# Global attention with three buffers of probability parts, and the GpSimd LayerNorm work of each batch in pieces

## What was changed

`parts` gets a third buffer, and its reuse waits for the transpose of three heads earlier instead of two. `xn` is dropped: the result's normalization is written in place, in `bk`, and `bk` moves into the last 512 columns of `stage`. GpSimd's LayerNorm work of a batch is dealt over the slots, one root, two tiles or the addition at a time, always behind the cast of the slot (two of the three LayerNorms stood ahead of it); the LayerNorm for the next block comes four to seven slots later, and VectorE's statistics move with them.

```diff
@@ -171,6 +171,7 @@
         rope = sb("rope", [P, 2, NT, 2, LD])
         qks = sb("qks", [P, 2, 2, LD])
         stage = sb("stage", [P, 4096])
+        bk = stage[:, 4096 - T:].rearrange("p (j c) -> p j c", j=NT)
         cols_raw = sb("cols_raw", [P, 9])
         b2c = sb("b2c", [P, DEPTH])
 
@@ -200,12 +201,10 @@
 
             vva = [[sa(f"va_{s}{n}", [P, NT, H, VROW], F16) for s in ("hi", "lo")] for n in range(2)]
             prob = [sa(f"prob{n}", [P, SCORES]) for n in range(2)]
-            parts = [sa(f"parts{n}", [P, 2 * SCORES], F16) for n in range(2)]
+            parts = [sa(f"parts{n}", [P, 2 * SCORES], F16) for n in range(3)]
             pt = [sa(f"pt{n}", [P, 2 * SCORES // P, P], F16) for n in range(3)]
             xt2 = [sa(f"xt2_{s}", [P, T], F32R) for s in ("hi", "lo")]
             xta = [xt, xt2]
-            xn = sa("xn", [P, NT, C])
-            bk = sa("bk", [P, NT, C])
             yt = [sa(f"yt_{s}", [P, T], F32R) for s in ("hi", "lo")]
             prob += [sa(f"prob{n}", [P, SCORES]) for n in (2, 3)]
             negmax = sa("negmax", [P, 2, NT, 2])
@@ -434,7 +433,7 @@
                 sp.wait_ge(p_lo, g + 1)
                 if g >= 3:
                     sp.wait_ge(y_ps, g - 2)
-                sp.dma_start_transpose(pt[g % 3][:, :, :], parts[g % 2][:, :]).then_inc(p_turned[g % 3], 16)
+                sp.dma_start_transpose(pt[g % 3][:, :, :], parts[g % 3][:, :]).then_inc(p_turned[g % 3], 16)
             for l in range(DEPTH):
                 local_moves(l)
                 for s in CSLOTS:
@@ -462,75 +461,98 @@
                 pool.tensor_tensor(r[:, :], v[:, :], mhalf[:, 0:NT], ALU.pow).then_inc(root, 1)
                 pool.wait_ge(root, 2 * n)
 
-            def a_normed(src, dst, m, r, done):
-                for j in range(NT):
-                    pool.tensor_scalar(dst(j), src(j), m[:, j, 0:1], r[:, j:j + 1],
-                                       ALU.subtract, ALU.mult).then_inc(done, 1)
-
-            def a_first_norm(b):
+            def a_high(g):
+
+                pool.wait_ge(s_exp, NT * (g // 2 + 1))
+                if g >= 3:
+                    pool.wait_ge(p_turned[g % 3], 16 * (g // 3))
+                pool.tensor_copy(parts[g % 3][:, HIGH:SCORES], prob[g % 4][:, HIGH:]).then_inc(p_rest, 1)
+
+            def a_low(g):
+                pool.wait_ge(p_hi, g + 1)
+                pool.wait_ge(p_rest, g + 1)
+                if g >= 3:
+                    pool.wait_ge(p_turned[g % 3], 16 * (g // 3))
+                pool.tensor_tensor(parts[g % 3][:, SCORES:], prob[g % 4][:, :], parts[g % 3][:, 0:SCORES],
+                                   ALU.subtract).then_inc(p_lo, 1)
+
+            def first_norm(b, js):
+                for j in js:
+                    pool.tensor_scalar(xh[:, j, :], x1[:, NT * b + j, :], mv0[:, j, 0:1], rstd0[:, j:j + 1],
+                                       ALU.subtract, ALU.mult).then_inc(xh_ready, 1)
+
+            def back_norm(b, js):
+                for j in js:
+                    pool.tensor_scalar(bk[:, j, :], bk[:, j, :], mv[:, j, 0:1], rstd[:, j:j + 1],
+                                       ALU.subtract, ALU.mult).then_inc(e_norm, 1)
+
+            def add_back(b):
+                here = slice(NT * b, NT * b + NT)
+                pool.wait_ge(e_norm, 9 * b + 4)
+                pool.tensor_tensor(x1[:, here, :], x1[:, here, :], bk[:, :, :], ALU.add).then_inc(e_norm, 1)
+
+            def out_norm(b, js):
+                for j in js:
+                    pool.tensor_scalar(xf[:, NT * b + j, :], x1[:, NT * b + j, :], mv[:, j, 0:1], rstd[:, j:j + 1],
+                                       ALU.subtract, ALU.mult).then_inc(e_norm, 1)
+
+            def first_root(b):
                 a_root(n_step, 2 * NT * (b + 1), mv0, vare0, rstd0, n_rstd, b + 1)
                 if b:
                     pool.wait_ge(t_ps, TURN[("x", b - 1)] + 1)
-                a_normed(lambda j: x1[:, NT * b + j, :], lambda j: xh[:, j, :], mv0, rstd0, xh_ready)
-
-            def a_high(g):
-
-                pool.wait_ge(s_exp, NT * (g // 2 + 1))
-                if g >= 2:
-                    pool.wait_ge(p_turned[(g - 2) % 3], 16 * ((g - 2) // 3 + 1))
-                pool.tensor_copy(parts[g % 2][:, HIGH:SCORES], prob[g % 4][:, HIGH:]).then_inc(p_rest, 1)
-
-            def a_low(g):
-                pool.wait_ge(p_hi, g + 1)
-                pool.wait_ge(p_rest, g + 1)
-                if g >= 2:
-                    pool.wait_ge(p_turned[(g - 2) % 3], 16 * ((g - 2) // 3 + 1))
-                pool.tensor_tensor(parts[g % 2][:, SCORES:], prob[g % 4][:, :], parts[g % 2][:, 0:SCORES],
-                                   ALU.subtract).then_inc(p_lo, 1)
-
-            a_first_norm(0)
+
+            def back_root(b):
+                a_root(e_step, 4 * NT * b + 2 * NT, mv, vare, rstd, e_rstd, 2 * b + 1)
+
+            def out_root(b):
+                a_root(e_step, 4 * NT * b + 4 * NT, mv, vare, rstd, e_rstd, 2 * b + 2)
+
+            first_root(0)
+            first_norm(0, range(NT))
             for p in ASLOTS:
                 for q in pair_at(p, -1):
                     a_low(2 * q)
                     a_high(2 * q + 1)
                     a_low(2 * q + 1)
-                b, s = divmod(p, PAIRS)
-                if s == 4 and 1 <= b < BATCH:
-                    a_root(e_step, 4 * NT * b, mv, vare, rstd, e_rstd, 2 * b)
-                    a_normed(lambda j: x1[:, NT * (b - 1) + j, :], lambda j: xf[:, NT * (b - 1) + j, :], mv, rstd, e_norm)
-                b, s = divmod(p, PAIRS)
-                if s == PAIRS - 1 and b + 2 < BATCH:
-                    a_first_norm(b + 2)
                 for q in pair_at(p, 0):
                     a_high(2 * q)
+                if p == -1:
+                    first_root(1)
+                    first_norm(1, range(NT))
                 b, s = divmod(p, PAIRS)
-                if s == 3 and 1 <= b < BATCH:
-                    here = slice(NT * (b - 1), NT * b)
-                    a_root(e_step, 4 * NT * b - 2 * NT, mv, vare, rstd, e_rstd, 2 * b - 1)
-                    a_normed(lambda j: bk[:, j, :], lambda j: xn[:, j, :], mv, rstd, e_norm)
-                    pool.wait_ge(e_norm, 9 * b - 5)
-                    pool.tensor_tensor(x1[:, here, :], x1[:, here, :], xn[:, :, :], ALU.add).then_inc(e_norm, 1)
+                if 2 <= b <= BATCH and s == 1:
+                    out_root(b - 2)
+                if 2 <= b <= BATCH and s == 2:
+                    out_norm(b - 2, (0, 1))
+                if 2 <= b <= BATCH and s == 3:
+                    out_norm(b - 2, (2, 3))
+                if 0 <= b < BATCH - 2 and s == 3:
+                    first_root(b + 2)
+                if 0 <= b < BATCH - 2 and s == 4:
+                    first_norm(b + 2, (0, 1))
+                if 1 <= b < BATCH and s == 5:
+                    back_root(b - 1)
+                    back_norm(b - 1, (0, 1))
+                if 1 <= b < BATCH and s == 6:
+                    back_norm(b - 1, (2, 3))
+                if 1 <= b < BATCH and s == 7:
+                    add_back(b - 1)
+                if 0 <= b < BATCH - 2 and s == 7:
+                    first_norm(b + 2, (2, 3))
 
             def a_last_norm(step):
 
-                b = BATCH
+                b = BATCH - 1
                 if step == 0:
-                    a_root(e_step, 4 * NT * b - 2 * NT, mv, vare, rstd, e_rstd, 2 * b - 1)
+                    back_root(b)
                 elif step in (1, 2):
-                    for j in (2 * step - 2, 2 * step - 1):
-                        pool.tensor_scalar(xn[:, j, :], bk[:, j, :], mv[:, j, 0:1], rstd[:, j:j + 1],
-                                           ALU.subtract, ALU.mult).then_inc(e_norm, 1)
+                    back_norm(b, (2 * step - 2, 2 * step - 1))
                 elif step == 3:
-                    here = slice(NT * (b - 1), NT * b)
-                    pool.wait_ge(e_norm, 9 * b - 5)
-                    pool.tensor_tensor(x1[:, here, :], x1[:, here, :], xn[:, :, :], ALU.add).then_inc(e_norm, 1)
+                    add_back(b)
                 elif step == 4:
-                    a_root(e_step, 4 * NT * b, mv, vare, rstd, e_rstd, 2 * b)
-                elif step in (5, 6):
-                    for j in (2 * step - 10, 2 * step - 9):
-                        n = NT * (b - 1) + j
-                        pool.tensor_scalar(xf[:, n, :], x1[:, n, :], mv[:, j, 0:1], rstd[:, j:j + 1],
-                                           ALU.subtract, ALU.mult).then_inc(e_norm, 1)
+                    out_root(b)
+                else:
+                    out_norm(b, (2 * step - 10, 2 * step - 9))
 
             def zero_gaps():
                 gaps = flat[:, 0:16 * GAP].rearrange("p (a n) -> p a n", n=GAP)
@@ -711,10 +733,10 @@
                 ex.then_inc(s_exp, 1)
 
             def a_high(g):
-                if g >= 2:
-                    act.wait_ge(p_turned[(g - 2) % 3], 16 * ((g - 2) // 3 + 1))
```

(24 more changed lines are left out.)

## The computation

```python
def attn(x, w_q, w_k, w_v, w_o):
    q, k, v = (einsum('ntc,hdc->nhtd', x, w) for w in (w_q, w_k, w_v))
    a = einsum('nhtd,nhsd->nhts', q, k) / sqrt(dk)
    a = softmax(where(mask, -inf, a), axis=-1)          # causal
    y = einsum('nhts,nhsd->nthd', a, v)
    return y.reshape(n, t, -1) @ w_o

x = x + layernorm(attn(layernorm(x)))
x = x + layernorm(two_layers(layernorm(x)))             # windowed attention, feed-forward
```

## Baseline

| | |
|---|---|
| median of three runs | 1615.88 us (1614.36 to 1619.78) |
| the profiled execution: its time, its span | 1612.76 us, 1611.0 us |
| TensorE busy over the span | 1371.5 us, 85% |
| GpSimd busy | 1210.2 us, 75% |
| VectorE busy | 1127.3 us, 70% |
| ScalarE busy | 1062.3 us, 66% |
| mean granted TensorE clock | 0.937 of full speed |
| a DMA transpose of `parts`, from issue to landing (median) | 5.2 us, 128 of them |

### Profiler output for the unedited kernel

How to read it: one execution, slowest core, us unless ns; L and a number is a source line. 1 busy time by engine, 2 the same in 40 slices (tenths; PEclk the granted TensorE clock), 3 DMA queues, 4 the chain that set the end, 5 groups by cost and what they waited for, 6 DMA issues and landing times.

```text
span 1611.0 us, 40503 instructions
## 1 busy us (share of the span) xinstructions
PE 1371.5 (85%) x15520; PEld 1042.4 (65%) x15520; DVE 1127.3 (70%) x2252; ACT 1062.3 (66%) x2301; POOL 1210.2 (75%) x1224
## 2 busy tenths in 40 slices
PE   3898888989898889866988998977968999899787
PEld 2566666666666656655777777765757777777565
DVE  2677676767676776756777878864658888778556
ACT  2677676767676767644656767665746777667577
POOL 2476878787878786866879888865768888888567
PEclk7999999999999999987889999997979999999899
DMA  6577676868676768671453444431014555544401
GB/s 166 92 138 132 113 130 119 132 119 142 118 132 116 132 119 139 110 126 27 71 103 71 73 77 80 79 77 26 5 27 71 77 78 80 78 69 78 73 14 53
DMA packets 502139, 147.57 MB, mean 92 GB/s; under 512 B 481554, under 2 KB 493372, under 8 KB 501948
## 3 DMA queue, kind: packets, MB, share of 16 engines
q1 hardware_dynamic: 498858, 144.20, 51.0%
q10 hardware_dynamic: 3090, 0.78, 0.2%
HBM read 8.40 MB, written 2.10 MB: 7 GB/s over the span
## 4 chain that ended last, share of the span: by engine, by line
POOL 21%; PE 17%; issue 6%; DMA 4%; ACT 4%; DVE 3%; SPq 0%; POOLq 0%; ACTq 0%; DVEq 0%
POOL lparts L546 5%; POOL work L564 5%; DMA lpt<-lparts 4%; POOL work L582 3%; PE quad L1540 3%; PE bank L310 2%; POOL work L552 2%; PE bank L312 2%; PE bank L311 2%; POOL big L621 1%; PE bank L1560 1%; PE wide L1517 1%; DVE mid L1009 1%; PE bank L1588 1%; PE quad L310 1%
## 5 line engine op out<-in xcount | busy, mean ns | idle before, releaser
L488 POOL TENSOR_TENSOR parts<-prob,parts 128x1280 f16<-128x1280 f32 x128 | 336.6, 2630 | 36.8 <-ACT parts L685 29.8
L709 ACT ACTIVATE prob<-quad,negmax 128x128 f32<-128x128 f32 (+3 forms) x512 | 239.6, 529 | 77.6 <-DVE negmax L1015 40.9
L1015 DVE TENSOR_REDUCE negmax<-quad 128x2 f32<-128x256 f32 (+3 forms) x256 | 210.4, 822 | 104.5 <-PE quad L1424 103.9
L685 ACT ACTIVATE mid<-bank 128x512 fp32r<-128x512 f32 x192 | 115.4, 601 | 165.0 <-PE bank L312 83.7
L1421 PE MATMUL quad<-mid 64*128 64x128 f32 (+3 forms) x1536 | 192.9, 357 | 10.1 <-ACT prob L709 10.0
L1540 PEld LDWEIGHTS quad<-big 64*128 64x128 f32 x3072 | 178.7, 190 | 27.6 <-issue 27.6
L1540 PE MATMUL quad<-big 64*128 64x128 f32 x3072 | 187.8, 276 | 0.0
L310 PE MATMUL wide<-va_hi,pt 128*128 128x65 f16 x1280 | 136.0, 197 | 57.0 <-DMA pt<-parts 56.2
L310 PEld LDWEIGHTS wide<-va_hi,pt 128*128 128x128 f16 x1280 | 118.8, 99 | 95.7 <-DMA pt<-parts 76.9
L481 POOL CAST parts<-prob 128x512 f16<-128x512 f32 x128 | 78.4, 612 | 124.0 <-DMA pt<-parts 112.2
L546 POOL TENSOR_TENSOR lparts<-lprob,lparts 128x512 f16<-128x512 f32 x128 | 148.8, 1163 | 26.2 <-ACT lparts L685 26.2
(11 more groups left out here) (212 smaller groups left out, 3818.7 us busy)
## 6 DMA issues: line engine op xcount, KB each, us to landing
vsh<-lva SPq DMA_DIRECT2D x112, 130.0 KB, 2.5
pt<-parts SPq DMA_TRANSPOSE x128, 5.2
lpt<-lparts SPq DMA_TRANSPOSE x128, 3.1
out<-xf SPq DMA_DIRECT2D x8, 256.0 KB, 2.3
stage<-in_L_ffn_wqkv SPq DMA_DIRECT2D x2, 768.0 KB
hs<-xf SPq DMA_DIRECT2D x10, 127.0 KB
hs<-xf ACTq DMA_DIRECT2D x6, 127.0 KB
stage<-in_L_ffn_w SPq DMA_DIRECT2D x2, 341.0 KB
```

What stands on the lines that cost most here:

```text
L488: pool.tensor_tensor(parts[g % 2][:, SCORES:], prob[g % 4][:, :], parts[g % 2][:, 0:SCORES], ALU.subtract).then_inc(p_lo, 1)
L685: return act.activation(dst, src, ACT.Copy)
L709: ex = act.activation(prob[(2 * q + e) % 4][:, SO[j]:SO[j] + SW[j]], bank[2 * (n % 2) + e][:, 0:SW[j]], ACT.Exp, bias=negmax[:, q % 2, j, ...
L1015: dve.tensor_reduce(negmax[:, q % 2, j, :], two[:, :, 0:SW[j]], AX.X, ALU.max, negate=True).then_inc(s_max, 1)
```

## Timing with the edit

Faster: a run takes 3.9% less time than it did.

The changed kernel takes 1552.15 us (median of four runs, 1549.07 to 1559.43) against 1615.14 us for the kernel before on the same chip. The ratio is 0.9611, with a 95% interval of 0.957 to 0.9652: 63 us, or 3.9%, faster.

What follows compares the result with a forecast made beforehand. No engine was taken as full; GpSimd's late probability tiles held TensorE back. About 35 us of waits plus perhaps 5 us of clock were expected, but 34 us was taken off 1615.88, giving 1582 us, range 1566 to 1606.

Steps and rivals of the forecast that it cites:

- The sum: Whole kernel: 35 us of TensorE's tile waits and perhaps 5 us of clock come back; 34 us was taken off 1615.88.
- GpSimd hands over late, and TensorE pays with its waits for transposed tiles: Between 40 and 715 us: late probability tiles cost TensorE 52.9 us in 40 waits; about two thirds, 35 us, return.
- GpSimd runs LayerNorms in one go at two places of each batch: GpSimd, each batch: at two places four normalizations run in one go, 3.14 us for one run, low parts behind them.
- The rest of the 52.9 us turns into waits for exponentials and VectorE: TensorE's tile waits: what remains beyond the 35 us regained becomes waits for ScalarE's exponentials and VectorE.
- Fewer gaps spare the clock perhaps 5 us: TensorE: fewer idle gaps avoid some of the clock's drops, perhaps 5 us.
- TensorE at 94% busy would give 22 us over eight batches, at 97% 41 us: TensorE's 74.45 us per batch would take 79.1 us at 94% busy or 76.8 at 97%, instead of 81.87.
- No slot gets more than about 3 us of extra GpSimd work: GpSimd's slots: with pieces of two normalizations, extra work stays within about 3 us per slot.
- VectorE's statistics might wait for GpSimd's later pieces: VectorE: statistics wait, stalling row maxima some 2 us twice a batch, giving about 1625 us; chance of slower 0.07.

## Review

### Why the prediction was too small

The prediction was 1582 us (34 us faster, range 1566 to 1606); the kernel took 1552.15 us, 63 us faster and outside the range. The direction and the main path were right: GpSimd hands the probability parts over too late, and TensorE waits for them. The sum was wrong.

**The main cause of the 63 us** is that GpSimd no longer hands over the probability parts late. Two things made it late, and the change takes away both. First, with two `parts` buffers a buffer went round in 8.5 us (cast, low part, a transpose of 5.1 us), just under TensorE's 9.1 us a slot, so that a delay was hardly made up for. Second, three whole LayerNorms a batch, 4.4 to 5.7 us each, were run in one go with probability work behind them. With the third buffer alone, the LayerNorms whole and at their old places, the kernel took 1593.05 us against 1614.57. With the pieces alone, on two buffers, it took 1611.21 us, no difference that can be told. With the three buffers and the new places but whole LayerNorms it took 1597.33 us. With both it takes 1552.15 us. With nearly all the arithmetic of the LayerNorms left out of the changed kernel it took 1551.01 us, although it starts about 4 us later: the pieces cost little there, some 6 us in the stretch from the first to the last value matmul. In that stretch TensorE's waits for transposed tiles were 56.2 us before, 48.4 us with the buffer alone, 53.5 us with the pieces alone and 22.6 us with both.

**The step that failed** is the sum. It counted one kind of TensorE's idle time, 35 us, and expected the rest to turn into other waits; it put the clock at 5 us; and it took 34 us where these two terms make 40. The profiles show 63.2 us between the spans. TensorE's idle time in the stretch fell by 44.2 us: 33.6 us of it waits for transposed tiles, 9.1 us waits of the score matmuls for exponentials, the rest small. Its busy time fell by 11.9 us. The stretch starts 0.6 us earlier, and 6.5 us lie behind it.

Point by point:

- *GpSimd hands over late, and TensorE pays with its waits for transposed tiles: two thirds of 52.9 us, 35 us.* Right. These waits fell from 52.9 to 20.1 us, 32.8 us (33.6 us over the whole stretch).
- *GpSimd runs LayerNorms in one go at two places of each batch.* It was three: the timeline of the kernel before has one for `xn` at 329.73 us, one for `xf` at 341.59 and one for `xh` at 370.50.
- *The rest of the 52.9 us turns into waits for exponentials and VectorE.* Wrong. All of TensorE's idle time in the stretch fell from 80.6 to 36.4 us, and the waits of the scores for exponentials did not rise but fell, from 10.0 us to 0.9. That is the third buffer's doing: in all four kernels with three buffers they were 0.9 to 1.1 us, in all four with two 8.7 to 13.4 us, whatever the LayerNorms did. ScalarE's waits for GpSimd (35.3 to 7.4 us) are not the reason, for with the third buffer alone they stayed at 38.3 us and the scores waited 1.1 us. What goes with the buffers is ScalarE's own wait for a transpose, ahead of its high part: 42.7 to 52.5 us with two buffers, at most 4.9 us with three. That it is this wait which delays the exponentials is likely, as they stand behind it in ScalarE's order, but was not tried apart.
- *Fewer gaps spare the clock perhaps 5 us.* The mechanism was right and the term too small: TensorE's busy time for the same work fell by 11.9 us, at a granted clock of 0.99 instead of 0.97 in that stretch. Where a whole LayerNorm with its addition still ran in one go, on three buffers, TensorE idled for 3.2 us in one gap and its mean granted clock was 0.66 in the 5 us behind it. The levels are 1.2 and 2.4 GHz; 0.66 is a mixture of both. The Trainium skill, "TensorE: Matmul & The Clock Gate", section "HAM oscillation — how this bites in real kernels", describes the same course, a wait for a DMA and then a cold start of the next tile; this trace agrees.
- *TensorE at 94% busy would give 22 us over eight batches, at 97% 41 us.* TensorE is indeed busy 94% now (567.4 of 603.8 us). The error was in the busy time that was divided by it, 74.45 us per batch. It came from one batch; over the stretch it was 72.4 us per batch before (579.3 / 8), and it is 70.9 us now, at the higher clock.
- *No slot gets more than about 3 us of extra GpSimd work.* Right, and worth far more than the prediction gave it. It never priced the two parts of the change apart. Cutting the LayerNorms is worth 47 us on three buffers (1597.33 us whole, by the ratios 0.9903 and 0.9611).
- *VectorE's statistics might wait for GpSimd's later pieces.* It did not happen: no wait of VectorE for a LayerNorm piece is in the view of waits. ScalarE's waits for VectorE's row maxima rose a little, from 40.9 to 48.7 us.

The 6.5 us behind the stretch (891.0 and 884.5 us) lie within the 883.7 to 891.0 us that this stage, nearly unchanged, took over all eight profiles, and have no cause here.

### What to carry to other kernels

An engine that is busy 75% can still set the pace, if its work comes in lumps. Compare each lump with the slack of one turn of the pipeline, not with the batch: here GpSimd needs 6.7 us (two casts and two low parts) of a 9.4 us slot (603.8 / 64), pieces of up to 3.0 us were nearly free, and runs of 4.4 us and more cost about 2 us each (47 us over 20 runs). Put such a piece where its engine waits anyway, not between two steps of a ring of buffers: with two buffers, moving the pieces from behind a head's cast to ahead of it was worth 36 us (1611.21 to 1572.71 us). And try the parts of a change together before judging either: here 21.5 and 3 us alone made 63 us together.

The Trainium skill, "Perfetto Trace Analysis", section "Identifying Performance Opportunities", says that the same gap repeated on the engine that should be full can mean too few buffers. The traces agree in part: GpSimd's 112.2 us of repeated waits did end with the third buffer, but most of TensorE's gaps stayed until the work was cut as well (48.4 us of waits for transposed tiles with the third buffer alone, 22.6 us with both).

### What the runs showed of the hardware that was not expected

Leaving nearly all the LayerNorm arithmetic out, 41 us of GpSimd's busy time in the stretch of the value matmuls (458.85 against 500.30 us), shortens that stretch of the changed kernel by only 6.2 us, and its whole time by nothing that can be measured (1551.01 us, with a start about 4 us later). On two buffers, moving up to 3 us of work per slot across one cast changed the time by 2.2%, about as much as leaving that arithmetic out did (2.0%, at the old places). A transpose of 128 x 2560 f16 took 5.0 to 5.3 us to land at the median in every kernel, from a DMA share of 0.71 to one of 0.80, so the transposes themselves were nowhere slowed down by the faster pace.
